# Gated attention in a decoder layer: a prefix scan for the decays, coefficients folded into the mask, and new instruction orders

### What does this kernel compute?

```python
q, k, v, w = short_conv(h @ Wq, cq), short_conv(h @ Wk, ck), short_conv(h @ Wv, cv), short_conv(h @ Ww, cv)  # 4 taps, silu
w = l2norm(w)                                  # per token and head
g = jax.nn.log_sigmoid(h @ Wf1 @ Wf2)          # log decay, per token, head and slot
beta = jax.nn.sigmoid(h @ Wb)                  # per token and head
def step(carry, xs):
    Sk, Sv = carry
    q_t, k_t, v_t, w_t, g_t, b_t = xs
    gt, bw = jnp.exp(g_t), b_t[:, :, None] * w_t
    Sk = Sk * gt[:, :, None, :] + k_t[..., :, None] * bw[:, :, None, :]
    Sv = Sv * gt[..., None] + bw[..., None] * v_t[:, :, None, :]
    a = softmax(jnp.einsum('bhd,bhdm->bhm', q_t, Sk) * SCALE)
    return (Sk, Sv), jnp.einsum('bhm,bhmd->bhd', a, Sv)
o = rmsnorm(o) * norm_w * sigmoid(h @ Wg1 @ Wg2 + bg2);   x = x + o @ Wo
```

### What does the change do?

The decay logits become one product with the slots on the partitions (the weights stationary, 512 tokens moving), with its exponential and logarithm in place in PSUM; VectorE then sums them along the tokens with a prefix scan whose multiplier tile `within` is 0 at the first token of each sequence and 1 elsewhere. The second product with `span` and GpSimd's copy of the logits' operand go. D now runs from the sequence's start instead of its middle, so the exponentials carry a constant offset of 40. GpSimd makes, per unit, a mask tile of coefficient times scaled causal mask, and VectorE multiplies both masked products by it; the transposed w is then taken out by a plain VectorE copy, and the transposed v by a plain ScalarE copy instead of a VectorE multiply. Banks, waits and the order of each engine's body are new.

```diff
 # tiles and constants
-        f1 = sb("f1_static", [P, G])
-        gtmp = sb("gtmp", [P, G])
+        decay = sb("decay", [P, G])
+        within = sb("within", [P, G])
+        mask = [sb(f"mask{i}", [P, G]) for i in range(2)]
+            pool.memset(within[:], 1.0).then_inc(within_set, 1)
+            pool.memset(within[:].rearrange("p (s t) -> p s t", s=NS)[:, :, 0:1], 0.0).then_inc(consts_set, 1)
...
 # GpSimd
-            def keep_f1(n, par, last=False):
-                    pool.tensor_copy(f1[:], f1T[:, cols]).then_inc(S["f1_s"], 1)
+            def weigh_mask(n, par):
+                pool.wait_ge(S["coef_s"], done(n))
+                pool.tensor_tensor(pairs(mask[par]), over_pairs(scaled_causal[:]), over(coef[:]), ALU.mult).then_inc(S["mask_s"], 1)
...
 # TensorE
             def decay_logits(n, par):
-                pe.wait_ge(S["f1_s"], done(n))
-                pe.wait_ge(S["convq3"], done(n - 1))
-                for p in range(NP):
-                    last = pe.matmul(pc(bank0, p), pc(f1, p), hw[par][:, W_F2:W_F2 + P], start=True, stop=True)
-                last.then_inc(S["gx"], 1)
+                pe.wait_ge(S["convq3"], done(n))
+                pe.matmul(bank4[:], hw[par][:, W_F2:W_F2 + P], f1T[:, cols], start=True, stop=True).then_inc(S["gx"], 1)
-            def decays_chan(n, par):
-                for p in range(NP):
-                    last = pe.matmul(pc(bank4, p), pc(gtmp, p), span, start=True, stop=True)
-                last.then_inc(S["dchan"], 1)
             def project_q(n, par):
-                pe.wait_ge(S["gexp_s"], done(n))
-                project(n, par, bank0, W_Q, "xq")
+                pe.wait_ge(S["x_low_s"], done(n // H))
+                pe.wait_ge(S["w_low_s"], done(n))
+                pe.wait_ge(S["decays_s"], done(n - 1))
+                project(n, par, bank4, W_Q, "xq")
             def key_query(n, par):
-                pe.wait_ge(S["siluq_s"], done(n))
+                pe.wait_ge(S["gate_s"], done(n))
...
 # ScalarE
-                act.activation(gtmp[:], bank0[:], ACT.Exp, scale=-1.0, accum_out=extremes[:, 0:1])\
+                act.activation(bank4[:], bank4[:], ACT.Exp, scale=-1.0, accum_out=extremes[:, 0:1])\
-                act.activation(gtmp[:], gtmp[:], ACT.Ln, bias=1.0).then_inc(S["gln_s"], 1)
+                act.activation(bank4[:], bank4[:], ACT.Ln, bias=1.0).then_inc(S["gln_s"], 1)
+            def keep_v(n, par):
+                act.wait_ge(S["vT"], done(n))
+                act.copy(v_tok[par][:], bank3[:]).then_inc(S["v_tok_s"], 1)
+                act.activation(expDneg[:], decay[:], ACT.Exp, bias=middle[:, 0:1], accum_out=extremes[:, 1:2]).then_inc(S["ndecay_s"], 1)
...
 # VectorE
-                dve.tensor_tensor(pairs(v_tok[par]), pairs(bank5), over(coef[:]), ALU.mult).then_inc(S["v_tok_s"], 1)
-                dve.tensor_tensor(pairs(wdec_tok), pairs(bank1), over(coef[:]), ALU.mult).then_inc(S["wdec_tok_s"], 1)
+                dve.tensor_copy(wdec_tok[:], bank1[:]).then_inc(S["wdec_tok_s"], 1)
+            def sum_decays(n, par):
+                dve.wait_ge(S["gln_s"], done(n))
+                dve.tensor_tensor_scan(decay[:], within[:], bank4[:], 0.0, ALU.mult, ALU.add).then_inc(S["decays_s"], 1)
-                dve.tensor_tensor(pairs(mix), pairs(bank2), over_pairs(causal), ALU.mult).then_inc(S["mix_s"], 1)
+                dve.tensor_tensor(mix[:], bank5[:], mask[par][:], ALU.mult).then_inc(S["mix_s"], 1)
-                dve.tensor_tensor(pairs(qk), pairs(bank1), over_pairs(scaled_causal[:]), ALU.mult).then_inc(S["qk_s"], 1)
+                dve.tensor_tensor(qk[:], bank3[:], mask[par][:], ALU.mult).then_inc(S["qk_s"], 1)
```

More of the change, by code:

```diff
@@ L315, in sum_y, with sum_extremes @@
                 pool.tensor_tensor(y[:], ssq[:], Zeps[par][:], ALU.add).then_inc(S["y_s"], 1)
+            def sum_extremes(n, par):
+                pool.wait_ge(S["decay_s"], done(n))
+                pool.tensor_tensor(total[:], total[:], extremes[:], ALU.add).then_inc(S["total_s"], 1)
             def split_Wo_high(n, par):
@@ L384, in body @@
                 if live > 2 and left > 1:
-                    sum_extremes(b + 1, other)
+                    decay_w(b + 1, other)
+                if live > 3:
+                    square_Z(b, par)
+                if live > 2 and left > 1:
+                    coefficients(b + 1, other)
+                    weigh_mask(b + 1, other)
                 if live > 3:
                     sum_y(b, par)
+                if live > 2 and left > 1:
+                    sum_extremes(b + 1, other)
                 if left > 3:
@@ L474, in before @@
                     pe.wait_ge(beta_exp_s, GROUPS)
-            for bank in (bank1, bank2,):
+            for bank in (bank3, bank5,):
                 pe.matmul(bank[:], zeros[:, 0:P], zeros[:], start=True, stop=True)
@@ L486, in project, with key_query @@
                 last.then_inc(S[step], 1)
+            def key_query(n, par):
+                pe.wait_ge(S["gate_s"], done(n))
+                for s0 in range(0, G, T):
+                    at, rows = slice(s0, s0 + T), slice(s0 % P, s0 % P + T)
+                    last = pe.matmul(bank3[rows, at], k[par][:, at], q[par][:, at], start=True, stop=True)
+                last.then_inc(S["att"], 1)
             def turn_wdec(n, par):
-                pe.wait_ge(S["qk_s"], done(n))
+                pe.wait_ge(S["wdec_s"], done(n))
                 for p in range(NP):
@@ L492, in turn_wdec, with outputs, decay_logits, project_k @@
                 last.then_inc(S["wdecT"], 1)
+            def outputs(n, par):
+                pe.wait_ge(S["mix_s"], done(n))
+                for p in range(NP):
+                    last = pe.matmul(pc(bank5, p), pc(mix, p), pc(v_tok[par], p), start=True, stop=True)
+                last.then_inc(S["o"], 1)
+            def decay_logits(n, par):
+                pe.wait_ge(weights_in[par], 16 * (n // 2 + 1))
+                pe.wait_ge(S["convq3"], done(n))
+                cols = bass.ts(n // H, G)
+                pe.matmul(bank4[:], hw[par][:, W_F2:W_F2 + P], f1T[:, cols], start=True, stop=True).then_inc(S["gx"], 1)
+            def project_k(n, par):
+                pe.wait_ge(S["wdec_tok_s"], done(n - 1))
+                project(n, par, bank1, W_K, "xk")
+            def score_product(n, par):
+                pe.wait_ge(S["qk_s"], done(n))
+                for p in range(NP):
+                    last = pe.matmul(pc(bank2, p), pc(wdec_tok, p), pc(qk, p), start=True, stop=True)
+                last.then_inc(S["scores"], 1)
             def turn_v(n, par):
-                pe.wait_ge(S["siluv_s"], done(n))
                 for p in range(NP):
-                    last = pe.transpose(pc(bank5, p), pc(v[par], p), ident)
+                    last = pe.transpose(pc(bank3, p), pc(v[par], p), ident)
                 last.then_inc(S["vT"], 1)
[L500 to L505, removed]
-                for p in range(NP):
-                    last = pe.matmul(pc(bank1, p), pc(wdec_tok, p), pc(qk, p), start=True, stop=True)
-                last.then_inc(S["scores"], 1)
-            def project_q(n, par):
-                pe.wait_ge(S["gexp_s"], done(n))
-                project(n, par, bank0, W_Q, "xq")
+            def project_v(n, par):
+                pe.wait_ge(S["o_tok_s"], done(n - 2))
+                project(n, par, bank5, W_V, "xv")
             def turn_score(n, par):
@@ L516, in turn_score @@
                 for p in range(NP):
-                    last = pe.transpose(pc(bank1, p), pc(score, p), ident)
+                    last = pe.transpose(pc(bank2, p), pc(score, p), ident)
                 last.then_inc(S["scoreT"], 1)
@@ L546, in turn_probs @@
                 for p in range(NP):
-                    last = pe.transpose(pc(bank1, p), pc(probs, p), ident)
+                    last = pe.transpose(pc(bank2, p), pc(probs, p), ident)
                 last.then_inc(S["probsT"], 1)
@@ L566, in probs_wdec @@
                     rows, late = slice(s0 % P, s0 % P + T), slice(s0 + T // 2, s0 + T)
-                    pe.matmul(bank2[rows, late], wdec[par][:, s0:s0 + T], pdec_chan[:, late], start=True, stop=True)
+                    pe.matmul(bank5[rows, late], wdec[par][:, s0:s0 + T], pdec_chan[:, late], start=True, stop=True)
                 for s0 in range(0, G, T):
                     rows, early = slice(s0 % P, s0 % P + T // 2), slice(s0, s0 + T // 2)
-                    last = pe.matmul(bank2[rows, early], wdec[par][:, early], pdec_chan[:, early], start=True, stop=True)
+                    last = pe.matmul(bank5[rows, early], wdec[par][:, early], pdec_chan[:, early], start=True, stop=True)
                 last.then_inc(S["pv"], 1)
-            def decay_logits(n, par):
-                pe.wait_ge(weights_in[par], 16 * (n // 2 + 1))
-                pe.wait_ge(S["f1_s"], done(n))
-                pe.wait_ge(S["convq3"], done(n - 1))
-                for p in range(NP):
```

(135 more changed lines are left out.)

204 lines of the change are left out of this document (86 added, 118 removed).

### Where does the old version spend its time?

The page is one execution under the profiler, slowest core; times in us unless marked ns, Lnnn a source line. Parts: engine busy times, 40 slices in busy tenths (PEclk is TensorE's granted clock), DMA queues, the critical chain, the costliest instruction groups (busy, mean ns, idle before and its releaser), DMA issues. The chain is left out here.

```text
span 1742.3 us, 41371 instructions
## 1 busy us (share of the span) xinstructions
PE 1640.5 (94%) x14763; PEld 1378.0 (79%) x14763; DVE 1319.2 (76%) x2368; ACT 1190.2 (68%) x3987; POOL 766.4 (44%) x1138
## 2 busy tenths in 40 slices
PE   5899999999999999999999999459999999998898
PEld 3688888888888888888888888347888888887686
DVE  4578888888888888888888888346777776775776
ACT  1568888878888878888888888256666666664210
POOL 3266666666666676666666675240110110110210
PEclk8899999999999999999999999669999999999899
DMA  3101011111111101101101110050000000000000
GB/s 139 32 31 46 30 46 46 36 40 46 33 43 46 46 30 46 46 30 46 46 32 46 46 42 20 10 208 1 2 0 0 0 0 0 0 0 1 10 16 24
DMA packets 16237, 59.33 MB, mean 34 GB/s; under 512 B 2105, under 2 KB 6337, under 8 KB 15169
## 3 DMA queue, kind: packets, MB, share of 16 engines
q1 hardware_dynamic: 16192, 58.76, 10.0%
HBM read 56.66 MB, written 2.10 MB: 34 GB/s over the span
## 5 line engine op out<-in xcount | busy, mean ns | idle before, releaser
L484 PE MATMUL bank<-x_high,w_high 128*128 (+1 forms) x512 | 220.9, 431 | 3.2 <-ACT gtmp L704 3.2
L484 PE MATMUL bank<-x_low,w_high 128*128 (+1 forms) x512 | 203.2, 397 | 0.0
L484 PE MATMUL bank<-x_high,w_low 128*128 (+1 forms) x512 | 202.8, 396 | 0.0
L866 DVE SCALAR_TENSOR_TENSOR w_chan<-bank,head_weights,w_chan 128x504 f32<-128x504 f32 (+2 forms) x192 | 139.8, 728 | 37.8 <-ACT w_chan L693 37.8
L356 POOL TENSOR_TENSOR wdec<-w_chan,expDneg 128x512 f32<-128x512 f32 x64 | 82.4, 1287 | 173.0 <-ACT w_chan L745 173.0
L323 POOL TENSOR_TENSOR w_low<-head_weights,w_high 128x1024 fp32r<-128x1024 f32 x64 | 153.9, 2404 | 5.2
L866 DVE SCALAR_TENSOR_TENSOR v_chan<-bank,head_weights,v_chan 128x504 f32<-128x504 f32 (+2 forms) x192 | 139.8, 728 | 5.9 <-ACT v_chan L693 3.5
L866 DVE SCALAR_TENSOR_TENSOR k_chan<-bank,head_weights,k_chan 128x504 f32<-128x504 f32 (+2 forms) x192 | 139.2, 725 | 4.5 <-ACT k_chan L693 4.5
L866 DVE SCALAR_TENSOR_TENSOR q_chan<-bank,head_weights,q_chan 128x504 f32<-128x504 f32 (+2 forms) x192 | 139.6, 727 | 2.3
L693 ACT ACTIVATE q_chan<-bank,head_weights 128x512 f32<-128x512 f32 x64 | 44.1, 689 | 126.5 <-PE bank L484 126.5
L484 PEld LDWEIGHTS bank<-x_high,w_low 128*128 128x128 f32 x512 | 97.4, 190 | 23.1
(11 more groups left out here) (248 smaller groups left out, 5550.1 us busy)
## 6 DMA issues: line engine op xcount, KB each, us to landing
head_weights<-in_w_heads SPq DMA_DIRECT2D x64, 648.5 KB, 3.9
x_all<-in_x SPq DMA_DIRECT2D x4, 512.0 KB, 8.6
Wo<-in_Wo SPq DMA_DIRECT2D x1, 2048.0 KB, 11.2
prep_raw<-in_xWq SPq DMA_DIRECT2D x2, 1024.0 KB, 6.8
prep_Wo<-in_xWo SPq DMA_DIRECT2D x2, 1024.0 KB, 9.8
experts<-in_experts SPq DMA_DIRECT2D x1, 2048.0 KB
out<-x_all SPq DMA_DIRECT2D x16, 128.0 KB, 1.7
prep_raw<-in_xWk SPq DMA_DIRECT2D x1, 1024.0 KB, 8.4
```

Source lines behind the costliest of these rows:

```text
L484: last = pe.matmul(bank[:], weights[par][:, cols], inputs[:, turn, kk, :], start=(kk + i == 0), stop=(kk == KH - 1 and i == 2))
L866: dve.scalar_tensor_tensor(out=d3[:, :, shift:T], in0=x3[:, :, 0:T - shift], scalar=weights[:, c:c + 1], in1=d3[:, :, shift:T], op0=ALU.mu ...
```

### How fast was the old version?

| | before |
|---|---|
| device time, median of 3 runs | 1746.07 us (1743.02 to 1746.33) |
| the profiled execution, its time / its span | 1744.12 us / 1742.3 us |
| TensorE (PE) busy | 1640.5 us, 94% of the span |
| weight loads (PEld) busy | 1378.0 us, 79% |
| VectorE (DVE) busy | 1319.2 us, 76% |
| ScalarE (ACT) busy | 1190.2 us, 68% |
| GpSimd (POOL) busy | 766.4 us, 44% |

### What happened to the run time?

New time over old: 0.9863, so faster.

The changed kernel takes 1720.88 us (median of 4 runs, 1719.64 to 1723.73) against 1745.62 us of the kernel before beside it: a ratio of 0.9863, 95% interval 0.9846 to 0.988. It is faster by 24.7 us or 1.4%, about half of the 51 us that were forecast. The time lies inside the range, near its upper end. Where a difference under 2% counts as the same time, this is the same, an outcome to which the prediction had given 0.04.

The account below looks back on a forecast made before the run. The prediction took TensorE as the bound of gated attention, at 16.2 us per unit. About 1.1 us removed less 0.3 us of waits keeps 0.8 us, over 64 units 51 us, giving 1695 us, range 1673 to 1730.

Parts of the forecast that it names:

- TensorE is the bound, so what it loses is gained: Gated attention: TensorE busy 397.9 of 400 us, so removing about 1.1 us of its work would bring 16.2 us to 15.1.
- About 1.1 us of TensorE's work per unit goes: On TensorE, the span product's 0.81 us goes, and the decay logits fall from 1.17 to 0.86 us.
- The scan takes 0.7 to 1.4 us and VectorE does not become the bound: VectorE loses the 0.68 us v multiply and gains a scan of one to two passes: 13.8 to 14.5 us per unit.
- The feared outcome: Scan of three passes or more, VectorE 15.3 us busy plus 1.5 idle: unit 16.8 us, 1784 us; slower given 0.09.
- ScalarE comes to about 14.1 us per unit: In gated attention, ScalarE rises from 13.5 to about 14.1 us per unit with the copy of v.
- Waits on TensorE cost 0.3 us per unit: Charge of 0.3 us per unit for waits on TensorE, with VectorE at 95% and ScalarE at 93% in fixed orders.
- Two places: Expected TensorE waits of some tenths: after key_query, and before project_q, whose weights GpSimd splits behind mask and extremes.
- 64 units times the gain of one: Gated attention has 64 units of 16.2 us; 0.8 us kept in each gives 51 us.
- A range of 1673 to 1730 us: Range for the whole kernel's time around 1695 us; faster 0.87, same 0.04, slower 0.09.

### Why the direction was right and the gain came out at half

**The main cause.** The change takes about 1.1 us of work per unit off TensorE, which had been busy 397.9 of 400 us: the second product for the decays (0.81 us) and part of the decay logits. Of this the prediction kept 0.8 us per unit, and only 0.42 us arrived, because the new order made a new wait: TensorE's q projection needs w_low, the low part of the split weights, and GpSimd reached that split too late in every unit. With GpSimd's small sum of the extremes moved from ahead of the split to behind it, and nothing taken off any engine's work, the changed kernel went from 1720.9 to 1680.1 us and its unit from 15.62 to 14.93 us, which is 1.11 us below the 16.04 us of before; TensorE is then busy 399.7 of 400 us again. So the new wait cost 0.69 us per unit, where the prediction had charged 0.3 us for all of TensorE's waits; 64 times the difference is 25 of the 26 us by which the gain fell short. With the gate's product moved into the wait instead, it took 1695.3 us.

**How the wait arises.** The steps that set the length of a unit of the changed kernel form a closed chain. These are its stations, from the timeline (start, duration, instruction):

```profile
710.48 1.06 PE L505 MATMUL bank<-v_tok,mix 128*128 128x128 f32 x8
711.58 0.28 ACT L697 ACTIVATE osq<-bank 128x128 f32<-128x128 f32 x1 [0.48 <-PE bank L505]
712.59 0.74 ACT L701 ACTIVATE expD<-decay,middle 128x512 f32<-128x512 f32 x1
713.50 0.19 POOL L343 TENSOR_TENSOR total<-total,extremes 128x3 f32<-128x3 f32 x1 [0.50 <-ACT expD L701]
713.78 0.40 POOL L346 CAST Wo_high<-Wo 128x256 fp32r x1
714.11 1.04 POOL L349 CAST w_high<-head_weights 128x1024 fp32r<-128x1024 f32 x1
715.24 2.40 POOL L351 TENSOR_TENSOR w_low<-head_weights,w_high 128x1024 fp32r<-128x1024 f32 x1
```

TensorE makes the outputs, ScalarE squares them and takes exp(D), GpSimd adds the extremes that exp(D) leaves, a 128x3 operation of 0.19 us that keeps the engine waiting 0.50 us, and only then makes Wo_high and splits the weights for 3.5 us. The split is over at 717.64 and the q projection starts at 717.83, 7.35 us behind the outputs. ScalarE's four squares, of which the first is shown, and their readouts run until 712.72. By the trace no station starts more than 0.2 us after the end of the one before it, so the chain holds no slack. From a q projection to the next outputs TensorE works without a wait for 8.22 us (702.26 to 710.48). The two parts make the 15.57 us from one q projection to the next; what shows that they set the unit is that nothing on the way is idle and what the changes to them did. Work put into the second part costs its full time: with the removed product put back there as idle work, 0.89 us long, the unit grew by 0.90 us and the kernel took 1770.3 us, 49.5 us more.

**Point by point.**

- **TensorE is the bound, so what it loses is gained.** Half right. Full use of an engine says that it is a bound, not that the next one is far off. With the product with span left out of the kernel before, and its order kept, the time fell by 17.4 us, where 64 times 0.81 us would be 52, and the unit by 0.26 us of 0.81: the v projection then waited for VectorE to empty the bank that it shares with the transposed outputs, a hand-over that the removed product had covered. With the new banks and orders all of the removed work can turn into time, but by themselves, with the wait that they bring, they gain nothing: with the product put back into the changed kernel it took 1770.3 us, more than the 1744.2 us of before. In the changed kernel the transposed outputs have a bank that only the w projection takes next, with the q projection and the gate's product in between. That this is how it gets past the hand-over is read from the two orders; the banks alone were not tried.
- **About 1.1 us of TensorE's work per unit goes.** Right: with the wait removed the unit is 1.11 us shorter than before. For the decay logits the prediction set 1.17 us busy against 0.86 us from start to start, two different measures, and both are too long by nearly the same. From start to start the small products took 1.08 us before:

```profile
607.12 1.16 PE L578 MATMUL bank<-head_weights,f_static 128*128 128x128 f32 x8
608.20 0.69 PE L585 MATMUL bank<-q_chan,k_chan 128*64 128x64 f32 x16
```

In the changed kernel the wide product and the first step of the projection behind it take 1.09 us together, where such a first step alone takes 0.31 to 0.33 us (702.26 to 702.59 in the timeline of that kernel). That leaves 0.76 to 0.78 us for the wide product:

```profile
711.38 1.02 PE L512 MATMUL bank<-f1T,head_weights 128*128 x2
711.84 0.79 PE L485 MATMUL bank<-x_high,w_high 128*128 x1
712.47 0.39 PE L485 MATMUL bank<-x_low,w_high 128*128 x1
```

- **The scan takes 0.7 to 1.4 us and VectorE does not become the bound.** Right: it took 1.21 us, and with a plain multiply in its place the kernel took 1722.4 us, the same as with it. The feared outcome, a scan of 2.1 us that makes the kernel slower, did not come. Its sum had left VectorE 1.5 us of idle time per unit at waits for other engines, where the busy times of before leave 16.2 - 13.8 = 2.4 us idle in all.
- **ScalarE comes to about 14.1 us per unit.** It came to 368.35/400 of 15.62 us, or 14.4 us, in part because the two exponentials of D took 0.26 us longer together than before. With TensorE's wait removed the unit is 14.93 us, so it did not become the bound either.
- **Waits on TensorE cost 0.3 us per unit.** This is the step that failed. Two places were named. Before key_query TensorE did not wait in any unit between 600 and 1000 us. Before the q projection, behind GpSimd's split, it did, but the size was not worked out: the wait cost 0.70 us by the timeline, and 0.69 us per unit when it was taken away. The sum of the extremes was named among the things ahead of the split as if its own length counted; what counted was that it waits for exp(D).
- **64 units times the gain of one.** Nearly right, in part by luck. The steady unit of before is 16.04 us, not 16.2, which had the group edges in it. The first and last units, which do not run in the steady order, lost 5.1 us: 3.9 us before unit 3 and 1.2 us behind the last gate product. But the last group gained 4.2 us more than the steady units did. In the start TensorE waited once 4.68 us for the decayed w, which GpSimd made only after it had split the inputs of the next group; the interval between two gate products that holds this wait is 29.57 us, and was 25.62 us before:

```profile
89.27 2.34 POOL L312 TENSOR_TENSOR x_low<-xT_all,x_high  x1 [0.17 <-POOL x_high L310]
91.56 1.26 POOL L319 TENSOR_TENSOR wdec<-w_chan,expDneg 128x512 f32<-128x512 f32 x1
92.88 1.11 PE L499 MATMUL bank<-cst,wdec 128*128 128x128 f32 x4 [4.68 <-POOL wdec L319]
```

No run tested the start by itself.

- **A range of 1673 to 1730 us.** The time lies in it only because it was wide: it allowed a gain of anything from 16 to 73 us.

### What carries over to other kernels?

When work is taken off a full engine, look in its order for what that work had covered: a bank that another engine must empty, or an operand that another engine is still making. The gain ends there: here after 0.26 us with the old order, and after 0.42 us with the new one. A tiny operation in a fixed order costs what it waits for, not what it takes: a 0.19 us sum ahead of 3.5 us of splitting was worth 40.8 us of the kernel. Where an engine waits once per unit, follow the chain from that wait around to itself before calling the other engines the bound, however busy they are. Its sum is the length of the unit by construction; what counts is whether every station starts when the one before it ends. If so, move work off the chain or into the wait, and see whether the unit shortens by as much.

### What did the hardware show?

- The scan took 1.21 us where one-pass operations of the same tile take 0.68 to 0.69 us on VectorE. The Trainium skill, "DVE: opcode table, instruction layouts, handler registers and perf-mode slots", section "6. Datapath and trigger behaviour", says that the built-in scan program runs at half throughput. The trace is near to that: 1.21 us is 1.75 times the 0.69 us of a one-pass operation. What keeps it below twice was not tried.
- The two exponentials of D took 0.71 and 0.74 us when they read a tile in SBUF with a bias tile, and 0.60 and 0.59 us before, when they read PSUM without one. Which of the two differences does it was not tried.
- GpSimd's product of two broadcast operands (mask) took 1.04 us, its product of two full tiles of the same shape (wdec) 1.28 us. The square of one full tile, which reads the same tile twice, took 1.04 us too.
- The wait that the trace writes at the q projection, 0.45 us, is less than what it costs: such transposes take 0.36 us from their start when a projection follows at once, and 1.06 us here, and taking the wait away gave 0.69 us per unit. Measured from start to start against the same pair of steps elsewhere, the price comes out right.
